# First chunks turned on TensorE, gate weights loaded first, and ternary weights rounded on VectorE and ScalarE

## The edit

Three things are changed.

- Chunks 0 to 3 are turned by products with the identity on TensorE (unit `tp`) and copied out by ScalarE, instead of by DMA. Chunks from 4 on are turned by DMA as before.
- The gate weights are loaded first, and the gate products and running sums of chunk 0 come ahead of the query and key products. The two bias rows, as a high and a low part, are built in place on partitions 0, 1, 32 and 33, with no transfer; the tile is then 128 partitions deep and zero elsewhere.
- A piece is rounded by multiplying with 1/scale and adding 1.5 * 2^23 in f32 on VectorE, taking the constant away on ScalarE, and clipping to -1 and 1 in bf16 on VectorE in the next slot. GpSimd's comparison is gone. The load of piece i+2 is released by ScalarE (`s_sub`) instead of by VectorE's last instruction.

```diff
 def first_units():
-    out = [("q", 0, u) for u in range(4)] + [("k", 0, u) for u in range(4)]
-    out += [("g", 0, 0, 0), ("g", 0, 0, 1), ("g", 0, 1, 0), ("g", 0, 1, 1)]
-    out += [("cum", 0, 0, 0), ("cum", 0, 0, 1), ("cum", 0, 1, 0), ("cum", 0, 1, 1)]
+    out = [("tp", cc, h) for cc in range(2) for h in range(2)]
+    out += [("g", 0, 0, 0), ("g", 0, 0, 1), ("cum", 0, 0, 0), ("cum", 0, 0, 1)]
+    out += [("g", 0, 1, 0), ("g", 0, 1, 1), ("cum", 0, 1, 0), ("cum", 0, 1, 1)]
+    out += [("tp", cc, h) for cc in range(2, 4) for h in range(2)]
+    out += [("q", 0, u) for u in range(4)] + [("k", 0, u) for u in range(4)]
     return out + [("v", 0, 0), ("v", 0, 1), ("col", 0)]
...
-    wnames = ["wq", "wk", "wgk", "wgc", "wv", "wo"]
+    wnames = ["wgk", "wgc", "wq", "wk", "wv", "wo"]
...
                 for cc in range(4):
-                    turn_xn(cc)
                     load_x(cc + 2)
-                    if cc % 2 == 1:
-                        store_xn(cc // 2)
                 e.wait_ge(s_lo, 1)
-                e.dma_start(bias4[2:4, :], wout[0][0:2, :]).then_inc(q_lo, 16)
-                e.wait_ge(q_lo, 16)
                 load_w(0)
                 load_w(1)
                 turn_kp(0)
                 turn_z(0)
+                store_xn(0)
+                store_xn(1)
...
-                def over(i):
-                    par = i % 2
-                    e.wait_ge(q_ld[par], 16 * ((64 + i) // 2 + 1))
-                    e.wait_ge(s_thr, 1)
-                    if i >= 2:
-                        e.wait_ge(q_scr[par], 16 * (i // 2))
-                    e.tensor_scalar(wout[par][:, :], wstage[par][:, :],
-                                    colst[:, i // 32:i // 32 + 1], 1.0,
-                                    ALU.is_gt, ALU.subtract).then_inc(s_gt, 1)
...
+                    if kind == "tp":
+                        h = u[2]
+                        e.wait_ge(s_xn, cc + 1)
+                        for j in range(4):
+                            at = 512 * h + 128 * j
+                            mm = e.matmul(out[:, 128 * j:128 * (j + 1)], xn_tm[:, at:at + 128], identb,
+                                          start=(j == 0), stop=(j == 3), skip_group_check=True)
+                        mm.then_inc(s_dense, 1)
...
+                    if kind == "tp":
+                        e.activation(of_chunk(xn_fm[(cc // 2) % 2], cc)[:, 4 * u[2]:4 * u[2] + 4, :],
+                                     four(src[:, :], 128), AF.Copy).then_inc(s_ev, 1)
...
+                def from_int(i):
+                    e.wait_ge(s_int, i + 1)
+                    if i >= 2:
+                        e.wait_ge(q_scr[i % 2], 16 * (i // 2))
+                    e.activation(wout[i % 2][:, :], wstage[i % 2][:, :], AF.Identity,
+                                 bias=cbias[:, 2:3]).then_inc(s_sub, 1)
...
-                def rounded(i):
+                def to_int(i):
                     par = i % 2
-                    e.wait_ge(s_gt, i + 1)
-                    e.scalar_tensor_tensor(wout[par][:, :], wstage[par][:, :],
-                                           colst[:, 32 + i // 32:33 + i // 32], wout[par][:, :],
-                                           ALU.is_ge, ALU.add).then_inc(s_tern, 1)
+                    e.wait_ge(q_ld[par], 16 * ((64 + i) // 2 + 1))
+                    e.tensor_scalar(wstage[par][:, :], wstage[par][:, :],
+                                    colst[:, i // 32:i // 32 + 1], ROUND,
+                                    ALU.mult, ALU.add).then_inc(s_int, 1)
+
+                def clip(i):
+                    e.wait_ge(s_sub, i + 1)
+                    e.tensor_scalar(wout[i % 2][:, :], wout[i % 2][:, :], 1.0, -1.0,
+                                    ALU.min, ALU.max).then_inc(s_tern, 1)
...
                     elif j > 64:
-                        rounded(j - 65)
+                        if j > 65:
+                            clip(j - 66)
+                        to_int(j - 65)
+                        if j == 128:
+                            clip(63)
```

More of the change, by code:

```diff
@@ L19 @@
 WCOLS = 768
+ROUND = 1.5 * 2.0 ** 23
 def gap_units(c, CH):
@@ L109, in build @@
         q_b1 = sem("q_b1")
-        q_lo = sem("q_lo")
         q_w = {n: sem("q_" + n) for n in wnames}
@@ L119, in build @@
         q_scr = [sem("q_scr0"), sem("q_scr1")]
-        s_hi, s_lo, s_init = sem("s_hi"), sem("s_lo"), sem("s_init")
+        s_hi, s_lo, s_init, s_zero = sem("s_hi"), sem("s_lo"), sem("s_init"), sem("s_zero")
         s_bn, s_var, s_rs, s_rstd, s_xn = [sem("s_" + n) for n in ("bn", "var", "rs", "rstd", "xn")]
@@ L131, in build @@
         s_Wn, s_Oe = sem("s_Wn"), sem("s_Oe")
-        s_abs, s_thr, s_gt, s_tern = [sem("s_" + n) for n in ("abs", "thr", "gt", "tern")]
+        s_abs, s_thr, s_int, s_sub, s_tern = [sem("s_" + n) for n in ("abs", "thr", "int", "sub", "tern")]
         q_b2 = sem("q_b2")
@@ L151, in build @@
         bones = consts[:, 448:576]
-        sel = [consts[0:4, 576:704], consts[0:4, 704:832]]
+        sel = [consts[:, 576:704], consts[:, 704:832]]
         b1_sb = sb("b1_sb", [128, 32], F32)
         lnkeep = sb("lnkeep", [128, 2 * CH], F32)
-        cbias = sb("cbias", [128, 2], F32)
+        cbias = sb("cbias", [128, 3], F32)
         pD = [ps("pD0", [128, 512], F32), ps("pD1", [128, 512], F32)]
@@ L207, in build @@
             wout = [sbA("wout%d" % i, [128, D], BF16) for i in range(2)]
-            bias4 = sbA("bias4", [4, D], BF16)
+            bias = sbA("bias", [128, D], BF16)
             b1_st = sbA("b1_st", [32, 128], F32)
@@ L216, in build @@
             rowst = sbA("rowst", [32, 128], F32)
-            colst = sbA("colst", [128, 64], F32)
+            colst = sbA("colst", [128, 32], F32)
             def half(t, q, p):
@@ L255, in store_xn @@
                 def store_xn(i):
-                    e.wait_ge(q_xn[0], 16 * (i + 1))
-                    e.wait_ge(q_xn[1], 16 * (i + 1))
+                    if i < 2:
+                        e.wait_ge(s_ev, dense.ev[("tp", 2 * i + 1, 1)])
+                    else:
+                        e.wait_ge(q_xn[0], 16 * (i - 1))
+                        e.wait_ge(q_xn[1], 16 * (i - 1))
                     e.dma_start(dxn[128 * i:128 * (i + 1), :],
@@ L279, in load_w @@
                     elif i >= 66:
-                        e.wait_ge(s_tern, i - 65)
+                        e.wait_ge(s_sub, i - 65)
                     e.dma_start(wstage[i % 2][:, :], tern_src(i % 64)).then_inc(q_ld[i % 2], 16)
@@ L297, in sync_a @@
                 load_x(1)
-                e.dma_start(wstage[0][0:1, :], dbgk.ap()[None, :]).then_inc(q_bg, 16)
-                e.dma_start(wstage[0][1:2, :], dbgc.ap()[None, :]).then_inc(q_bg, 16)
+                for at in (0, 32):
+                    e.dma_start(wstage[0][at:at + 1, :], dbgk.ap()[None, :]).then_inc(q_bg, 16)
+                    e.dma_start(wstage[0][at + 1:at + 2, :], dbgc.ap()[None, :]).then_inc(q_bg, 16)
                 e.dma_start(b1_st[:, :], db1.ap().rearrange("(c p) -> c p", p=128)).then_inc(q_b1, 16)
                 for cc in range(4):
-                    turn_xn(cc)
                     load_x(cc + 2)
-                    if cc % 2 == 1:
-                        store_xn(cc // 2)
                 e.wait_ge(s_lo, 1)
-                e.dma_start(bias4[2:4, :], wout[0][0:2, :]).then_inc(q_lo, 16)
-                e.wait_ge(q_lo, 16)
                 load_w(0)
@@ L373, in gpsimd_a @@
                             spread(c + 1)
-                        if tern_at.get((c, s), 0) > 64:
-                            over(tern_at[(c, s)] - 65)
             def tensor_a(e):
@@ L388, in piece @@
                             e.wait_ge(s_ev, dense.ev[b])
-                    if kind in ("q", "k"):
+                    if kind == "tp":
[6 more added lines that the diff above has]
+                        mm.then_inc(s_dense, 1)
+                    elif kind in ("q", "k"):
                         w = W["w" + kind]
@@ L393, in piece @@
                         if u[2] == 0:
-                            e.wait_ge(q_xn[0], 16 * (cc + 1))
-                            e.wait_ge(q_xn[1], 16 * (cc + 1))
+                            if cc < 2:
+                                e.wait_ge(s_ev, dense.ev[("tp", 2 * cc + 1, 1)])
+                            else:
+                                e.wait_ge(q_xn[0], 16 * (cc - 1))
+                                e.wait_ge(q_xn[1], 16 * (cc - 1))
                         for b in range(2):
@@ L411, in piece @@
                             if cc == 0:
-                                e.wait_ge(q_lo, 16)
-                            e.matmul(out[:, :], sel[u[2]], bias4[:, 512 * h:512 * (h + 1)],
+                                e.wait_ge(s_lo, 1)
+                                e.wait_ge(s_ev, dense.ev[("tp", 1, 1)])
+                            e.matmul(out[:, :], sel[u[2]], bias[:, 512 * h:512 * (h + 1)],
```

(47 more changed lines are left out.)

## The program it belongs to

```python
xn = layernorm(x)
# attention part: 16 heads, 64 x 64 states, a scan over the tokens
q, k, v = xn @ W_q, xn @ W_k, xn @ W_v
aK = sigmoid(xn @ Wg_K + bg_K)
aC = sigmoid(xn @ Wg_C + bg_C)
# per token: S_K, C_QV and G decayed by aK, aC, and updated with k, q, v
# o = q @ (S_K @ C_QV - G)
att = o @ W_o
# FFN part
def ternary(w):
    scale = max(mean(abs(w)), 1e-8)
    return clip(round(w / scale), -1, 1)
ffn = gelu(xn @ ternary(W1).T + b1) @ ternary(W2).T + b2
y = x + att + ffn
```

## Where the time went without the edit

| what | before |
|---|---|
| median of 3 runs | 2282.94 us (2272.48 to 2447.73) |
| the profiled execution | 2270.3 us |
| its span, slowest core | 2268.7 us |
| first product of queries / of gates / first scan step | 52.53 / 97.45 / 119.44 us |
| PE busy | 1953.1 us, 86% |
| DVE busy | 782.0 us, 34% |
| ACT busy | 828.4 us, 37% |
| POOL busy | 282.0 us, 12% |
| first and last POOL comparison of a piece | 621.8 and 1190.4 us |

### Profiler output for the unedited kernel

One profiled execution on the slowest core, in us unless ns is written; L12 is line 12 of the kernel. 1 busy time (PEld: TensorE's weight loads), 2 busy tenths in 40 slices (PEclk: granted clock), 3 DMA queues, 4 the chain that ended last, 5 costly groups with the idle time before them and its releaser, 6 DMA issues.

```text
span 2268.7 us, 45888 instructions; the slowest of 8 cores (2248.7 to 2268.7 us)
## 1 busy us (share of the span) xinstructions
PE 1953.1 (86%) x18176; PEld 1252.0 (55%) x18336; DVE 782.0 (34%) x1247; ACT 828.4 (37%) x1603; POOL 282.0 (12%) x107
## 2 busy tenths in 40 slices
PE   0499999999989779778879625999999999999999
PEld 0255556555555455445545414666666666666666
DVE  1045455454565555656555301111111111111110
ACT  0246655556634334434344211222222222222222
POOL 0000000000043544444440000000000000000000
PEclk9799999999999889999999857999999999999999
DMA  9834455345444454553451198111111111111110
GB/s 182 155 80 118 122 138 124 114 107 136 127 127 129 121 143 126 136 149 106 142 131 34 49 186 184 57 64 62 62 57 56 56 56 57 57 56 56 56 45 22
DMA packets 230279, 226.05 MB, mean 100 GB/s; under 512 B 174484, under 2 KB 174644, under 8 KB 230072
## 3 DMA queue, kind: packets, MB, share of 16 engines
q1 hardware_dynamic: 223688, 210.00, 34.4%
q0 software_dynamic: 6384, 13.11, 3.5%
HBM read 143.37 MB, written 50.33 MB: 85 GB/s over the span
## 4 chain that ended last, share of the span: by engine, by line
PE 68%; DMA 9%; SPq 6%; issue 5%; DVE 4%; POOL 3%; ACT 3%; DVEq 0%; ACTq 0%; POOLq 0%
PE pD L417 10%; PE pD L963 10%; PE pU L949 9%; PE pB L949 9%; PE pD L399 6%; PE pT L963 5%; PE pS L963 5%; PE pD L440 4%; DMA xn_fm<-xn_tm 3%; POOL wout L365 3%; DMA w1scr<-wout 3%; DMA w2scr<-wout 2%; SPq L916 2%; SPq L913 2%; PE pD L413 1%
## 5 line engine op out<-in xcount | busy, mean ns | idle before, releaser
L975 ACT ACTIVATE h_fm<-pU,b_sb 128x256 bf16<-128x256 f32 x256 | 121.3, 474 | 540.3 <-PE pU L949 539.8
L949 PE MATMUL pU<-xnB_fm,W1T 128*128 128x256 bf16 x2048 | 246.2, 274 | 51.9 <-DMA W1T<-w1scr 51.9
L365 POOL TENSOR_SCALAR wout<-wstage,colst 128x1024 bf16<-128x1024 f32 x64 | 240.2, 3760 | 260.1 <-DMA w1scr<-wout 142.4
L949 PE MATMUL pB<-xnB_fm,W1T 128*128 128x256 bf16 x2048 | 245.7, 273 | 0.0
L949 PEld LDWEIGHTS pU<-xnB_fm,W1T 128*128 128x128 bf16 x2048 | 201.0, 98 | 79.4 <-issue 52.3
L963 PE MATMUL pD<-W2T,h_fm 128*128 128x512 bf16 x1008 | 222.8, 379 | 0.8
L949 PEld LDWEIGHTS pB<-xnB_fm,W1T 128*128 128x128 bf16 x2048 | 201.1, 98 | 23.8
L399 PE MATMUL pD<-xn_fm,wq_sb 128*128 128x256 bf16 x1024 | 121.9, 276 | 55.9 <-DMA xn_fm<-xn_tm 52.5
L963 PEld LDWEIGHTS pD<-W2T,h_fm 128*128 128x128 bf16 x1024 | 100.0, 98 | 121.0
L975 ACT ACTIVATE h_fm<-pB,b_sb 128x256 bf16<-128x256 f32 x256 | 121.3, 474 | 103.3 <-PE pB L949 102.9
L777 DVE SCALAR_TENSOR_TENSOR wout<-wstage,colst,wout 128x1024 bf16<-128x1024 f32 x64 | 95.9, 1498 | 144.4 <-POOL wout L365 144.4
(11 more groups left out here) (118 smaller groups left out, 2616.3 us busy)
## 6 DMA issues: line engine op xcount, KB each, us to landing
wstage<-w SPq DMA_DIRECT2D x128, 512.0 KB, 5.1
x_sb<-x SPq DMA_DIRECT2D x32, 512.0 KB, 5.1
xB_sb<-x SPq DMA_DIRECT2D x32, 512.0 KB, 4.6
y<-outB_sb SPq DMA_DIRECT2D x32, 512.0 KB, 2.9
xnpart<-xn_fm SPq DMA_DIRECT2D x16, 512.0 KB, 4.2
ypart<-out_sb SPq DMA_DIRECT2D x32, 256.0 KB, 2.9
w1scr<-wout SPq DMA_DIRECT2D x32, 256.0 KB, 5.5
w2scr<-wout SPq DMA_DIRECT2D x32, 256.0 KB, 5.4
```

Of the source, the lines that this page charges most:

```text
L365: e.tensor_scalar(wout[par][:, :], wstage[par][:, :], colst[:, i // 32:i // 32 + 1], 1.0, ALU.is_gt, ALU.subtract).then_inc(s_gt, 1)
L949: mm = e.matmul(out, W1T[:, FF * k + 128 * fc:FF * k + 128 * (fc + 1)], xnB[ti % 2][:, 256 * k:256 * (k + 1)], start=(k == 0), stop=(k == ...
L975: e.activation(h_fm[:, 256 * fc:256 * (fc + 1)], f1_banks[fc % 4][:, 0:256], AF.Gelu, bias=b1_sb[:, fc:fc + 1]).then_inc(s_h, 1)
```

## Measured

The changed kernel takes 2142.73 us (2139.94 to 2144.39, four runs) against 2277.71 us for the kernel before in the same comparison.

The account below looks back on a forecast made before the run. TensorE was taken to set the order wherever the change acts, idle at the start and held up during rounding. From 2282.94 us, 27 us for the start and 40 us for rounding came off: about 2216 us, range 2188 to 2248 us.

Parts of the forecast that it names:

- both places: The start, forecast to gain 27 us, and the rounding stretch, forecast to gain 40 us.
- about 55 us over the 580 us of rounding: Rounding stretch: TensorE loses 47 us per 500 us while GpSimd holds VectorE; about 55 us in all, forecast gain 40 us.
- The 15 us to be given back: Rounding: added VectorE and ScalarE instructions, and ScalarE inheriting the store wait, take back 15 us of the gain.
- The rival of a slower kernel, 2321 us,: Rounding: 65 us of GpSimd's store waits reach TensorE through ScalarE, rounding gain lost, 2321 us; no separate chance given.
- The start: 27 us: Before the first scan step: turns by products save 33 us; first key and Z turns against the last weight return 6.
- 79 us were estimated: Start: value weight, fifth of six landing evenly by about 95 us, lands near 79 us; its products and rest need 6.
- the 47 us that the busy time gives: Rounding: at the earlier rate of TensorE busy time, the 500 us window would be 453 us, so 47 us are lost.

## Looking back

### Why the prediction was wrong

The prediction said 2216 us, within 2188 to 2248 us, and the time is 2142.73 us. The direction and both places were right; the forecast gain was half of what came.

- **Main cause of the measured time.** VectorE works off one queue. In the kernel before, the second half of rounding a weight piece stood there in the same slot as GpSimd's first half, so VectorE waited 144.4 us for GpSimd, up to 10.2 us at a time, and what TensorE needed next stood behind it. Moving this one instruction to the next slot, with everything else as before, took 95.6 us off (2281.28 to 2185.70 us), although GpSimd stayed as busy. The change does the same with its clipping. That GpSimd was dropped is not what gained: the changed kernel with the old GpSimd arithmetic, and VectorE's half one slot later, took 2140.14 us, against 2142.73 us.
- **The step that failed: "about 55 us over the 580 us of rounding", cut to 40 us.** It took the idle time of TensorE for all that was lost, and scaled it from shares of busy time. The traces show 87.9 us gained from chunk 15 to chunk 29, the stretch with the rounding. With the old rounding alone put back into the changed kernel it took 2241.88 us, so the rounding is worth 91 to 99 us, and not 40. The missing part was in the busy time: for the same products TensorE was busy 471.8 us with rounding and 446.7 us without it, at a granted clock of 0.94 against 0.99. Query and key products of 256 columns took 287 ns in the one group that was hit (keys) and 273 ns elsewhere, output products 411 against 379 ns. These 25 us go away with the waits: with VectorE's half moved one slot the clock was 1.00, TensorE was busy for 447.0 us, and both were back at 273 and 379 ns. In the trace before, one wait of 5.11 us for VectorE has a granted clock of 1.00 ahead of it and 0.50 right behind it. The Trainium skill, "TensorE: Matmul & The Clock Gate", section "HAM oscillation — how this bites in real kernels", tells of waits for a DMA between groups of products, in which the clock falls, so that the next group starts slow. The trace agrees, here for waits for VectorE: up to 5.5 us each, and a mean granted clock of 0.94.
- **The 15 us to be given back.** ScalarE was expected to inherit the wait for the stores and to hold up the dense banks. It did inherit the wait, but small: 11.7 us before its 64 instructions. The two VectorE instructions (747 and 417 ns) are together shorter than the one they replace (1502 ns). Given back were 9.6 us, and the waits point to ScalarE, whose 1.15 us for each piece is new: with the old arithmetic and VectorE's half one slot later, chunks 15 to 29 took 469.3 us in the mean of the cores, against 478.9 us with the new arithmetic, and TensorE's largest sum of waits for ScalarE was 10.5 us against 21.5 us. So this term was right in kind and somewhat too large.
- **The rival of a slower kernel, 2321 us,** needed a quarter of GpSimd's 260.1 us of waiting to reach TensorE through ScalarE. Against this stand the 11.7 us of ScalarE's own waits for stores.
- **The start: 27 us, by 33 us at the first scan step and 6 us back.** This held. The first scan step came 33.0 us earlier, and GpSimd's tile for chunk 1, a mark that both kernels have, came 26.7 us earlier; the runs give 22.6 us (start and bias tile together less the bias tile alone). That the first figure fits to the tenth is luck: the value weight landed at about 82.5 us where 79 us were estimated, and what follows it took 3.9 us where some 6 us were. The wait for the first turned keys was 4.27 us.
- **What the prediction did not have: the bias tile.** The diff makes the bias product 128 partitions deep instead of 4, and the prediction has no term for that. Alone it took 16.8 us off (2281.28 to 2264.47 us), 0.2 us in a unit of gates (one bias product and eight products with the weights). The Trainium skill, "TensorEngine Tiling (Array Packing)", section "Key Properties", says that a change of the tiling mode drains TensorE. The trace fits it, 2.14 us for a unit with the 4-partition product in it and 1.94 us with the deep one, while the product itself kept its 0.38 us; that a product over 4 partitions is such a change, and that the drain is what these 0.2 us are, was not tested apart.

The order that would have given the size: count the rounding stretch in chunks, and compare with the chunks ahead of it. Seven pairs of chunks took 568.6 us with rounding and 485.0 us without, 83.5 us more, in the trace of the kernel before alone. Even its two coarse windows had it by their counts: 5186 products in the 480 us ahead of the rounding and 4658 in 500 us with it. At the earlier rate those take 431 us, so 69 us of the 500 were lost, and not the 47 us that the busy time gives.

### What to carry to other kernels

- Where an engine that feeds the critical one takes part in a side job with another engine, put its second half one slot later than the first half. It costs a little buffering and no instruction. Here one such move was worth 95.6 us, and replacing the slow engine was then worth nothing: seven pairs of chunks took 478.9 us with the new arithmetic and 469.3 us with the old.
- Price a disturbed stretch by its time for each unit of work against an undisturbed one, not by its idle share: waits of the engine that bounds the time can also slow its work behind them, as here by 25 us. And look at how long single waits are, not only at their sum: 130 us in waits of 2.1 us cost some 10 us in their stretch, 144 us in waits of 4.5 us cost 84 to 88 us.
- A product over very few partitions between full ones is not free. Filling it up with zeros to 128 partitions made each unit 0.2 us shorter.

### What the runs showed of the hardware

- The bias product takes 0.38 us with 4 partitions and with 128, but with 4 the unit around it is 0.2 us longer, and 128 of them in the kernel made 16.8 us.
- A comparison of 128x1024 elements, f32 in and bf16 out, takes 3.70 us on GpSimd; on VectorE an instruction of the same form (the normalization) takes 0.81 us.
- GpSimd and VectorE instructions take longer beside each other, but on the whole mildly here. With GpSimd 263 us busy in a stretch of 477 us, its comparison took 3.92 us in the mean against 3.69 us at the least, and VectorE's half of a piece 1.40 us against 1.26 us; the longest took 4.78 and 2.13 us.
- A turn of a chunk by DMA landed 3.1 us after its issue in the median of the kernel before, and up to 22.0 us while the weights loaded and the DMA engines were full. By products with the identity on TensorE the same turn takes 1.01 us there and 1.08 us of copies on ScalarE.
